# Four attention stages of a transformer kernel: batches overlapped in one unrolled schedule, row maxima loaded as rows of Q, head outputs sorted by transfers

### What does this kernel compute?

```python
def _L1_xattn_ref(values, keys, query, mask, W_out, b_out):
    ...
    scores = jnp.einsum('bqhd,bkhd->bhqk', q, k)
    scores = jnp.where(mask == 0, jnp.float32(-1e+20), scores)
    attn = jax.nn.softmax(scores / jnp.float32(E ** 0.5), axis=3)
    out = jnp.einsum('bhqk,bkhd->bqhd', attn, v).reshape(b, l, e)
    out = out @ W_out.T + b_out
    return out
# L2_xattn: the same with a mask by key alone (B, 1, 1, S)
# L3_xattn: one mask for all batches, logits + mask * -1000000000.0
# L3_ffn:   scores = jnp.where(causal, scores, jnp.float32(-1e+30))
```

### Which lines change?

`attend` is written anew; its callers follow. The schedule is unrolled, with four sets of Q and K. The maximum's three bf16 parts go, by transfers, into three further rows of Q against rows of ones in K, so the selector matmuls are gone. The sorting of heads, by matmuls before, is done by 32 transfers per batch out of `o_heads` into `o_raw` and `o_sum`; the row sum is produced eight times so that each feature has its own. The loads of Q and K are 24 per batch (26 with a key mask), each twice as large. In pass A, the third and the fourth stage add their mask on VectorE while reducing; the first stage keeps its mask matmul; the causal stage leaves out blocks that are hidden altogether. Splitting the maxima moves from VectorE to GpSimd. The stages' preparation writes wider tiles of V. Lines of the old `attend` are in the listing above and are left out here, as are guards and the parts that the last lines of each block do not need.

```diff
+    KB = KR + 3
+    NP = 4
...
+        def load(n):
+            p = n % NP
+            parts = lambda w: C.qk_parts[w, :, :, n * S:(n + 1) * S].rearrange("k (g x d) t -> x k d g t", x=2, d=HD)
+            sp.wait_ge(ones_set, SETS * (p + 1))
+            sp.wait_ge(half_set, SETS * (p + 1))
+            if n >= NP:
+                sp.wait_ge(b_ready, 8 * (n - NP) + 8)
+            for s0, count, qp, kp in STACK:
+                for x in range(2):
+                    for k in range(count):
+                        rows = slice(64 * x + HD * (s0 + k), 64 * x + HD * (s0 + k + 1))
+                        sp.dma_start(QS[rows, p, :, :], parts(0)[x][qp]).then_inc(stacked[p], 16)
+                        sp.dma_start(KS[rows, p, :, :], parts(1)[x][kp + k]).then_inc(stacked[p], 16)
             if A.key_mask is not None:
+                for x in range(2):
+                    sp.dma_start(KS[64 * x + ROWS:64 * x + ROWS + 1, p, :, :], A.key_mask(n)).then_inc(stacked[p], 16)
+        def place_max(n):
+            sp.wait_ge(nm_kept, n + 1)
+            for x in range(2):
+                for k in range(3):
+                    row = 64 * x + KR + k
+                    sp.dma_start(QS[row:row + 1, n % NP, :, :], NMT[(3 * x + k) * NG:(3 * x + k + 1) * NG, n % 2, :]).then_inc(m_placed, 16)
+        def place_out(n, half):
+            sp.wait_ge(o_kept, 2 * n + half + 1)
+            if n >= 2:
+                sp.wait_ge(o_normed, n - 1)
+            for g in range(2):
+                for j in range(4):
+                    h = 8 * half + 4 * g + j
+                    sp.dma_start(oraw[HD * h:HD * (h + 1), n % 2, :], OH[32 * j:32 * j + HD, half, g, :]).then_inc(o_placed[half], 16)
+                    sp.dma_start(osum[HD * h:HD * (h + 1), n % 2, :], OH[32 * j + HD:32 * j + 2 * HD, half, g, :]).then_inc(o_placed[half], 16)
+        load(0)
+        load(1)
+        load(2)
+        place_max(0)
+        for n in range(B):
+            if n >= 1:
+                place_out(n - 1, 1)
+            if n + 3 < B:
+                load(n + 3)
+            place_out(n, 0)
+            if n + 1 < B:
+                place_max(n + 1)
+        place_out(B - 1, 1)
...
+        def pass_a(n, i):
...
+            g, x = i // 2, i % 2
+            if i == 0:
+                pe.wait_ge(stacked[n % NP], 16 * LOADS * (n // NP + 1))
+            if 16 * n + i >= 2:
+                pe.wait_ge(a_max, 16 * n + i - 1)
+            r = slice(64 * x, 64 * x + KR)
+            for t in range(2):
+                keys = P if A.causal and t == 0 else S
+                mm = nc.tensor.matmul(bankA[x][:, t * S:t * S + keys], QS[r, n % NP, g, t * P:(t + 1) * P], KS[r, n % NP, g, 0:keys], start=(t == 0), stop=(A.hide is None), skip_group_check=True)
+            if A.hide is not None:
+                mm = nc.tensor.matmul(bankA[x][:, :], C.identb[:, :], A.hide(n), start=False, stop=True, skip_group_check=True)
+            mm.then_inc(a_ready, 1)
...
+        def pass_b(n, sl):
...
+            p = n % NP
+            if sl == 0:
+                pe.wait_ge(m_placed, 96 * (n + 1))
+            if 8 * n + sl >= 2:
+                pe.wait_ge(p_ready, 8 * n + sl - 1)
+            bank = bankB[sl % 2]
...
+            for kt in range(2):
+                q0 = P if A.causal and kt == 1 else 0
+                for x in range(2):
+                    r = slice(64 * x, 64 * x + KB)
+                    mm = nc.tensor.matmul(bank[:, x, kt * S:(kt + 1) * S - q0], KS[r, p, sl, kt * P:(kt + 1) * P], QS[r, p, sl, q0:S], start=(kt == 0), stop=plain, skip_group_check=True)
+            if A.causal:
+                for x in range(2):
+                    for kt in range(2):
+                        mm = nc.tensor.matmul(bank[:, x, kt * S:kt * S + P], C.identb[:, :], A.MK[:, :], start=False, stop=(kt == 1), skip_group_check=True)
...
+        def values(n, q):
...
+            pe.wait_ge(p_ready, 8 * n + 2 * q + 2)
+            if q % 2 == 0 and 2 * n + q // 2 >= 1:
+                pe.wait_ge(o_kept, 2 * n + q // 2)
+            for kt in range(2):
+                q0 = P if A.causal and kt == 1 else 0
+                for j in range(4):
+                    h = 4 * q + j
+                    out = bankO[32 * j:32 * j + 32, q % 2 * S + q0:q % 2 * S + S]
+                    mm = nc.tensor.matmul(out, A.VA[:, 2 * n + kt, 2 * HD * h:2 * HD * h + 32], PT[:, (2 * q + j // 2) % 4, j % 2, kt * S:(kt + 1) * S - q0], start=(kt == 0), stop=(kt == 1), skip_group_check=True)
+            mm.then_inc(pv_done, 1)
+        for n in BATCHES:
+            values(n - 1, 2)
+            pass_a(n + 1, 5)
+            pass_a(n + 1, 6)
+            values(n - 1, 3)
+            pass_a(n + 1, 7)
+            pass_b(n, 0)
+            pass_a(n + 1, 8)
+            project(n - 2)
+            pass_a(n + 1, 9)
+            pass_b(n, 1)
+            pass_a(n + 1, 10)
+            pass_b(n, 2)
+            pass_a(n + 1, 11)
+            pass_b(n, 3)
+            pass_a(n + 1, 12)
+            pass_a(n + 1, 13)
+            values(n, 0)
+            pass_a(n + 1, 14)
+            pass_b(n, 4)
+            pass_a(n + 1, 15)
+            pass_b(n, 5)
+            pass_a(n + 2, 0)
+            values(n, 1)
+            pass_a(n + 2, 1)
+            pass_b(n, 6)
+            pass_a(n + 2, 2)
+            pass_b(n, 7)
+            pass_a(n + 2, 3)
+            turn_max(n + 1)
+            pass_a(n + 2, 4)
...
+        for p in range(NP):
+            if A.key_mask is not None:
+                nc.vector.memset(QS[96:128, p, :, :].rearrange("p g n -> p (g n)").bitcast(F32), TWO_BF16_ONES).then_inc(ones_set, 1)
+            nc.vector.memset(KS[96:128, p, :, :].rearrange("p g n -> p (g n)").bitcast(F32), TWO_BF16_ONES).then_inc(ones_set, 1)
...
+            if A.seen is None:
+                last = nc.vector.tensor_reduce(mx[:, n % 2, :, x, g], bankA[x].rearrange("p (t k) -> p t k", t=2), AX.X, ALU.max)
+            else:
+                for t in range(2):
+                    keys = P if A.causal and t == 0 else S
+                    last = nc.vector.tensor_tensor_reduce(seen[:, x, t, 0:keys], bankA[x][:, t * S:t * S + keys], A.seen(n)[:, t, 0:keys], 1.0, -3e38, ALU.add, ALU.max, accum_out=mx[:, n % 2, t, x, g:g + 1])
...
+        def normalise(n):
...
+            dve.wait_ge(o_placed0, 256 * (n + 1))
+            dve.wait_ge(o_placed1, 256 * (n + 1))
+            nc.vector.reciprocal(rec[:, :], osum[:, n % 2, :]).then_inc(inverted, 1)
+            dve.wait_ge(inverted, n + 1)
+            if n >= 1:
+                dve.wait_ge(y_ready, n)
+            nc.vector.tensor_tensor(oT[:, :], oraw[:, n % 2, :], rec[:, :], ALU.mult).then_inc(o_normed, 1)
...
     @block.gpsimd
...
+        for n in range(B):
+            pool.wait_ge(a_max, 16 * n + 16)
+            if n >= 1:
+                pool.wait_ge(nm_turned, n)
+            m = mx[:, n % 2, :, :, :]
+            st.then(nc.gpsimd.tensor_scalar(neg[:, :, :, :], m, -1.0, None, ALU.mult))
+            st.then(nc.gpsimd.tensor_copy(nm[:, :, :, 0, :], neg[:, :, :, :]))
+            st.then(nc.gpsimd.tensor_tensor(nr[:, :, :, :], neg[:, :, :, :], nm[:, :, :, 0, :], ALU.subtract))
+            st.then(nc.gpsimd.tensor_copy(nm[:, :, :, 1, :], nr[:, :, :, :]))
+            st.then(nc.gpsimd.tensor_tensor(nr[:, :, :, :], nr[:, :, :, :], nm[:, :, :, 1, :], ALU.subtract))
+            nc.gpsimd.tensor_copy(nm[:, :, :, 2, :], nr[:, :, :, :]).then_inc(nm_ready, 1)
...
+            act.wait_ge(b_ready, i + 1)
+            if i >= 4:
+                act.wait_ge(pv_done, i // 2 - 1)
+            nc.scalar.activation(PT[:, sl % 4, :, 0:SPAN], bankB[sl % 2][:, :, 0:SPAN], ACT.Exp, scale=A.scale).then_inc(p_ready, 1)
...
     @block.scalar
...
+        for n in BATCHES:
+            keep_max(n + 1)
+            weights(n, 7)
+            weights(n + 1, 0)
+            weights(n + 1, 1)
             keep_out(n, 1)
+            weights(n + 1, 2)
+            weights(n + 1, 3)
+            weights(n + 1, 4)
+            weights(n + 1, 5)
+            keep_out(n + 1, 0)
+            weights(n + 1, 6)
...
+A.hide = lambda b: A.MQ[:, b, :, :].rearrange("p t s -> p (t s)")
+A.causal, A.seen, A.masks, A.hide = False, None, None, None
+A.seen = lambda b: A.MF[:, :, :]
+    A.causal, A.masks, A.hide = True, None, None
+    A.seen = lambda b: A.MQ[:, :, :]
```

More of the change, by code:

```diff
@@ L795, in attend, with body @@
     KR = ROWS + (1 if A.key_mask is not None else 0)
+    KB = KR + 3
     LOADS = 4 * sum(n for _, n, _, _ in STACK) + (2 if A.key_mask is not None else 0)
[L798 to L803, removed]
+    NP = 4
+    SETS = 2 if A.key_mask is not None else 1
+    SPAN = P + S if A.causal else 2 * S
+    def body(stacked0, stacked1, stacked2, stacked3, ones_set, half_set, a_ready, a_max, nm_ready, nm_turned, nm_kept, m_placed, b_ready, p_ready, pv_done, o_kept, o_placed0, o_placed1,
+             inverted, o_normed, y_ready, added, own_p):
```

(303 more changed lines are left out.)

37 lines of the change are left out of this document (19 added, 18 removed).

### Where does the old version spend its time?

One profiled execution on the slowest core, in us unless ns is written; L12 is line 12 of the kernel. 1 busy time (PEld: TensorE's weight loads), 2 busy tenths in 40 slices (PEclk: granted clock), 3 DMA queues, 4 the chain that ended last, 5 costly groups with the idle time before them and its releaser, 6 DMA issues. The chain is left out here.

```text
span 4724.8 us, 71694 instructions
## 1 busy us (share of the span) xinstructions
PE 3782.6 (80%) x22866; PEld 2297.9 (49%) x22866; DVE 2910.2 (62%) x7820; ACT 2276.9 (48%) x5144; POOL 1339.6 (28%) x913
## 2 busy tenths in 40 slices
PE   4952992377899699789969988996998499939978
PEld 3730330133577377557737755773775134313445
DVE  4456448654787588678758867875886433364433
ACT  1011331133687488568738866884886222223321
POOL 0000000000564366256526634652663000000000
PEclk6555996688899899999989999998999799969989
DMA  0001100110000000000000000000000100011000
GB/s 19 0 5 63 30 15 5 43 35 24 21 5 5 26 5 5 21 8 5 5 25 5 4 22 8 5 5 25 4 5 3 46 22 20 7 50 30 17 27 9
DMA packets 134485, 80.46 MB, mean 17 GB/s; under 512 B 57834, under 2 KB 125304, under 8 KB 134140
## 3 DMA queue, kind: packets, MB, share of 16 engines
q1 hardware_dynamic: 134140, 76.22, 5.6%
HBM read 56.12 MB, written 13.64 MB: 15 GB/s over the span
## 5 line engine op out<-in xcount | busy, mean ns | idle before, releaser
L1642 PE MATMUL psum<-Wqkv,xs 128*128 128x512 f32 x1152 | 634.5, 639 | 97.2 <-DVE xs L1757 64.9
L994 DVE TENSOR_REDUCE mx<-psum 128x2 f32<-128x512 f32 x512 | 332.9, 688 | 520.4 <-PE psum L891 427.0
L1865 POOL TENSOR_TENSOR t<-qk,TB 128x512 f32<-128x512 f32 x384 | 568.2, 1501 | 58.1 <-ACT sqk L1892 58.1
L1815 DVE CUSTOM_DVE_ANT_0 sml<-psum,win,nrq 128x160 f32<-128x160 f32 (+1 forms) x1536 | 471.6, 363 | 179.9 <-PE psum L1666 177.4
L1944 ACT ACTIVATE el<-sml,nml 128x160 f32<-128x160 f32 (+1 forms) x1536 | 510.0, 408 | 51.3 <-DVE nml L1815 49.6
L1062 ACT ACTIVATE PT<-psum 128x1024 f32<-128x1024 f32 x256 | 261.6, 1024 | 491.4 <-PE psum L913 491.3
L1870 POOL TENSOR_TENSOR t<-t,t 128x1024 f32<-128x1024 f32 x192 | 458.2, 2386 | 16.2 <-DVE t L1767 1.2
L1688 PEld LDWEIGHTS psum<-VV,pO 128*128 128x128 f32 x3072 | 379.2, 192 | 57.2 <-issue 37.3
L1688 PE MATMUL psum<-VV,pO 128*128 128x65 f32 x3072 | 389.1, 270 | 6.6 <-ACT pO L1959 6.1
L1873 POOL TENSOR_TENSOR t<-t,rt 128x512 f32<-128x512 f32 x192 | 205.7, 1072 | 659.7 <-DVE rt L1780 659.2
L145 POOL TENSOR_TENSOR xc<-xc,y 128x512 f32<-128x512 f32 x64 | 92.6, 1467 | 934.3 <-ACT y L159 934.3
(11 more groups left out here) (473 smaller groups left out, 7121.4 us busy)
## 6 DMA issues: line engine op xcount, KB each, us to landing
qk_parts<-parts SPq DMA_DIRECT2D x24, 512.0 KB, 2.6
QS<-qk_parts SPq DMA_DIRECT2D x768, 16.0 KB
KS<-qk_parts SPq DMA_DIRECT2D x768, 16.0 KB
Wqkv<-in_L_ffn_Wqkv_dram SPq DMA_DIRECT2D x18, 512.0 KB, 4.5
VP<-VV SPq DMA_DIRECT2D x192, 32.5 KB, 1.9
Wo<-in_L_ffn_Wo_dram SPq DMA_DIRECT2D x6, 512.0 KB, 6.3
mi<-in_mask_Bx1xSxS_ik_dram SPq DMA_DIRECT2D x1, 2048.0 KB
place<-in_head_places_dram SPq DMA_DIRECT2D x4, 512.0 KB, 4.4
```

The lines of the kernel that those rows point to most:

```text
L994: nc.vector.tensor_reduce(mx[:, :, h], bankA[h % 2][:, :].rearrange("p (t k) -> p t k", t=2), AX.X, ALU.max).then_inc(a_max, 1)
L1642: nc.tensor.matmul(F[:, :], xs[:, u // 2 % 2, u % 2 * P:(u % 2 + 1) * P], Wqkv[:, w:w + CH], start=True, stop=True).then_inc(p_full, 1)
L1815: last = nc.vector.tensor_tensor_reduce(sm[:, c % 2, k, 0:W], SC[c % 2][:, hh, x * W:(x + 1) * W], win[:, u % 2, 0, KW - W:KW], nrq8[:, u ...
L1865: nc.gpsimd.tensor_tensor(t2[:, :, H, d * H2:(d + 1) * H2], qk[:, :, H, (1 - d) * H2:(2 - d) * H2], TB[:, u % 2, :, d * H2:(d + 1) * H2].u ...
```

### What were the times without the change?

| what | value |
|---|---|
| median of 3 runs (lowest to highest) | 4729.24 us (4727.98 to 4732.92) |
| profiled execution, its own time | 4726.6 us |
| its span in the profile | 4724.8 us |
| busy: PE, DVE, ACT, POOL | 80%, 62%, 48%, 28% |
| mean share of the 16 DMA engines, queue q1 | 5.6% |
| transfers of QS and of KS | 768 and 768, 16.0 KB each |
| L1062 exponentials, all four stages | 256, 1024 ns each |

### What did the forecast say?

SyncE's queue, in a closed chain, was to set the pace: about 30 us a batch with loads, 24 or less without. Stage changes plus a few us per stage from dropped tables gave 80 us less: 4650 us, range 4530 to 4820.

### Faster or slower?

The edit cost 6.2% of the run time.

The kernel takes 5023.57 us (median of 4 runs, 5005.08 to 5034.89) against 4730.32 us before: a ratio of 1.0616, 95% interval 1.0583 to 1.0649. It is slower, where 80 us less were forecast, and outside the forecast range. The profiled execution after has a span of 5019.6 us.

What follows compares the result with a forecast made beforehand.

Steps and rivals of the forecast that it cites:

- closed chain: SyncE's queue: next batch's pass B waits for maxima behind loads and outputs, which wait for this batch's second exponential; about 30 us.
- the price of that term: SyncE's queue: 32 output transfers a batch, each at a load's 0.33 us, 11 us in all.
- the way to the other side: Output transfers, SBUF to SBUF: 0.63 us each adds 9 us to most batches, some 200 us, for 4850 us; slower 0.29.
- the forecast's terms: Four attention stages: first about the same, second 10 us longer, third 4 x 10 + 3 x 16 us shorter, fourth about 15 shorter.
- a few us per stage: Each stage: dropping the load of selector and placing tables saves this much.
- the six maxima: SyncE's queue, each batch: six one-row transfers at 0.61 us each hold it 3.7 us.
- The pause in the chain: Between a batch's maxima and its outputs: 1.9 us to land and an estimated 5 us of scores and exponentials.
- TensorE's saving: Selector, placing and some mask matmuls removed: work falls about a third in the first stage, more in the others.

### Why was the prediction wrong?

- **The main cause: the 32 output transfers of a batch, issued one by one from SyncE, each hold its queue 0.67 us.** They make 21.4 of the 34 us of issues that stand in a closed chain with the next batch's pass B, so that a batch of the first stage takes 43 us, while loads go on, where it took 27. With four large transfers of the same bytes in their place, and the sorting left out, the kernel took 4517.0 us instead of 5023.6, and with half of them, those of the row sums, left out 4697.1. Whether the 32 would cost less from another engine's queue was not tried.
- **The step that failed is the price of that term.** The prediction gave the outputs the price of a load from DRAM, 0.33 us, and so 11 us a batch; they take 21.4. The trace of before had a nearer row, an SBUF to SBUF transfer of 0.63 us each (four in 2.52 us). It was named only as the way to the other side, though its source and destination both lay in SBUF, as those of the new transfers do, and a load's source does not. Of the 374 us between forecast and result, taking 16 of the 32 away gave back 326 us, 72 to 84 us in each of the four stages.
- **The rest is spread, and not taken apart further.** With those 16 left out, the four stages took 330, 274, 306 and 267 us in the profile, where the forecast's terms make 290, 260, 288 and 259. These terms add up to 93 us less than before, and a few us per stage were to come on top, so the 80 us less that were forecast are not their sum. Smaller terms were off too: loads go on in five of a stage's eight batches, not four, and the six maxima hold the queue 4.1 to 4.4 us, not 3.7.
- **The chain itself was right.** The prediction said that the maxima stand in the queue behind the loads and both output halves, and that the first of those waits for the batch's second exponential. With the loads issued ahead of the outputs, and nothing else changed, the kernel took 4909.7 us, 114 us less; a batch of the first stage fell from 43 to 34 us, the bare sum of its issues.
- **The pause in the chain was reckoned too short in two stages of four.** 1.9 us to land and 5 us of work were forecast. In the steady middle of a stage the queue stood still for 8.9 us in the first stage and 9.4 to 11.4 us in the third, but for 5.9 and 6.5 us in the second and the fourth, which grew all the same. In the first stage TensorE comes out of a wait of 8.97 us, and in the 9 us behind it its granted clock is 0.50, that is 1.2 GHz. The Trainium skill, "TensorE: Matmul & The Clock Gate", section "HAM oscillation — how this bites in real kernels", describes a kernel in which TensorE waits for a transfer in every turn and starts every turn at the low clock; the trace agrees with it, with 0.50 in four pauses of that stage in a row. With the four large transfers, two pauses of the first stage had a granted clock of 1.00 and took 6.6 and 6.3 us, near the forecast; so the low clock makes some 2.3 to 2.6 of the 8.9 us. Two heads' pass A and a projection also stand between the two score groups, which start their exponentials 4.5 us apart.
- **The way to the other side was right in kind and short in size.** It put the time at 4850 us if the outputs cost 0.63 us, with 9 us more in most batches and 200 us in all. What half of them gave back is 10.2 us for each of the 32 batches, 326 us.
- **TensorE's saving is real, though by count smaller than forecast.** About a third less work was forecast for the first stage and more for the others. By the count of weight loads, it fell by 22% there (1729 to 1345), and by 27%, 35% and 23% in the others. With the four large transfers all stages were shorter than before the change (269, 225, 275 and 215 us against 290, 250, 376 and 274). In the kernel as changed the queue gave it all back: only the third stage, with three masks gone from pass A, came out near even (382 against 376 us).
- **Where else the time could have gone:** the program outside the four stages differs by some 6 us in all, so nothing else is needed to account for the result.

The Trainium skill, "DMA: Bandwidth & Descriptors", section "Anatomy of one DMA — SWDGE (gpsimd) path", puts a sequencer's dispatch of a transfer at about 50 ns and most of its fixed 2 us at the wait for the write's receipt, for transfers issued from GpSimd. No run here issues transfers from GpSimd; of those on SyncE's queue the landing is near that figure, with 1.9 us for the 64 KB outputs, while one issue held the queue 0.31 us for a load and 0.62 us for an output, and in a chain of 62 of them that, not the landing, set the time.

### What carries over to other kernels?

Before work is moved from matmuls to transfers, count the transfers of one turn of the loop and multiply by what one holds its queue, taken from the row whose source, destination and shape are nearest: here 62 issues made 34 us, where a batch with four large output transfers took 24 us in all. Then look for what the queue waits for in order: a transfer that the next turn needs should not stand behind ones that wait for this turn's end, and loads that wait for nothing go where the queue would pause. Moving a piece off the busiest engine pays only as far as the next resource allows, and a queue has no busy line in the table of engines.

### What did the runs show of the hardware?

What a transfer holds SyncE's queue does not follow its bytes: a 32 KB load from DRAM 0.31 us, an 8 KB output from SBUF to SBUF 0.62 us (0.67 us from start to start), a 64 KB one of 64 rows 0.47 to 0.60 us, 4 KB of maxima into one row about 0.64 us (six in 4.05 to 4.36 us). Eight times the bytes cost no more, which is why four transfers moved the bytes of 32, though not sorted, in about a tenth of the queue's time (2.2 us against 21.4 us a batch). Why SBUF to SBUF costs about twice a load was not tried and stays open.
